# Routed mixture in half tiles, and the last batch's shared expert ahead of the experts

## What was changed

The list is now filled up by half tiles of 64 rows, so 80 tiles of 128 rows hold any routing: (8192/64 + 32)/2. The two halves of a tile may belong to different experts. Each gate, up and down product becomes two, one for each half, with 64 columns of TensorE's array each. The second half's weights are copied within SBUF ahead of use, the gate and up weights by ScalarE, the down weights by VectorE. A tile may load up to two experts' weights; the ring has eight buffers. One number for each tile holds both halves' expert, ring position and whether to load. The shared expert of the last batch is calculated in the first stage with the others, and the third stage has no TensorE work; the shared weights are no longer held through the second stage. The table of tiles is calculated for half tiles (not shown).

```diff
@@ -27,9 +27,11 @@
 TOK = NB * S
 TT = TOK // P
 
-TILES = TOK * TOP // P + EXPERTS
+PART = P // 2
+TILES = (TOK * TOP // PART + EXPERTS) // 2
 SLOTS = TILES * P
-WRING = 4
+WRING = 8
+RING_AT, FRESH_AT, NEXT_AT = 5, 8, 9
 LN_EPS = 1e-5
 SIM_EPS = 1e-6
 
...
         sb = lambda name, shape, dt=F32: ctx.enter_context(nc.sbuf_tensor(name, shape, dt))
         sem = signals(nc, ctx, DISPATCH_SIGNALS)
         ps = ctx.enter_context(nc.psum_tensor("ps_dispatch", [P, 8, 512], F32))
-        xT = sb("x5T_most", [P, KC, TOK - S])
+        xT = sb("x5T_rows", [P, KC, TOK])
         x = sb("x5_most", [P, TT - NT, E])
-        columns_of = lambda b: M.xT_last[:, :, :] if b == NB - 1 else xT[:, :, b * S:(b + 1) * S]
+        columns_of = lambda b: xT[:, :, b * S:(b + 1) * S]
         router = sb("router", [P, KC, EXPERTS])
         before = sb("before", [P, P])
         iota = sb("iota", [P, EXPERTS])
-        tile_no = sb("tile_no", [P, 3])
+        tile_no = sb("tile_no", [P, 4])
         ident = sb("ident_d", [P, P])
         ones = sb("ones_d", [P, P])
         sh = Held()
-        sh.gate, sh.up, sh.down, sh.ps, sh.sem = M.ws_gate, M.ws_up, M.ws_down, ps, sem
+        sh.gate = sb("ws_gate", [P, KC, FF])
+        sh.up = sb("ws_up", [P, KC, FF])
+        sh.down = sb("ws_down", [P, NF, E])
+        sh.ps, sh.sem = ps, sem
         logitsT = sb("logitsT", [P, S])
...
                     pe.wait_ge(sem["hidden_ready"], n * NF + NF + 2)
                     for j in range(NT):
                         down(n, j)
+                for f in range(NF):
+                    gate_up(NB - 1, f)
+                pe.wait_ge(sem["hidden_ready"], NB * NF + 2)
+                for j in range(NT):
+                    down(NB - 1, j)
...
                 silu(0, 7)
-                with act.Fori(1, NB - 1) as n:
+                with act.Fori(1, NB) as n:
...
                     for j in range(NT):
                         add_shared(n, j)
-
-
-EXPERT_SIGNALS = """w_loaded row_loaded0 row_loaded1 row_turned rowT_ready gu_psum silu_done h_rows h_turned hT_ready
+                dve.wait_ge(sem["shared_ready"], (NB - 1) * NT + 2)
+                for f in range(NF):
+                    hide(NB - 1, f)
+                dve.wait_ge(sem["scattered"], 16 * TT * TOP)
+                for j in range(NT):
+                    row = M.acc[:, TT - NT + j, :]
+                    shared_add(nc, dve, sh, NB - 1, j, row, row)
+
+
+EXPERT_SIGNALS = """w_loaded00 w_loaded01 w_loaded10 w_loaded11 gu_copied dn_copied row_loaded0 row_loaded1 row_turned rowT_ready gu_psum silu_done h_rows h_turned hT_ready
 y_psum y_ready y_stored0 y_stored1 ident_loaded""".split()
 PEEL = 4
 
...
         w_dn = sb("w_dn", [P, WRING, 2, E])
+        own_gu = sb("own_gu", [P, 2, KC, 2 * INNER])
+        own_dn = sb("own_dn", [P, 2, E])
         rows = sb("rows", [P, 2, E])
...
                     q = number(i, p)
-                    expert = sp.value_load(M.tile_info[0:1, bass.ds(q, 1)], min_val=0, max_val=EXPERTS - 1)
-                    at = sp.value_load(M.ring_at[1:2, bass.ds(q, 1)], min_val=0, max_val=WRING - 1)
-                    fresh = sp.value_load(M.tile_info[2:3, bass.ds(q, 1)], min_val=0, max_val=1)
-                    if later(i, WRING // 2):
-                        sp.wait_ge(sem["y_psum"], q - WRING + 1)
-                    if later(i, 1) or p:
-                        sp.wait_ge(sem["w_loaded"], 32 * (q - 1) + 32)
-                    new = fresh > 0
-                    sp.dma_start(w_gu[:, bass.ds(at, 1), :, :].rearrange("p a k n -> p (a k n)"),
-                                 T["w_gu"][bass.ds(expert, 1), :, :].rearrange("a p n -> p (a n)"), cond=new
-                                 ).then_inc(sem["w_loaded"], 16)
-                    sp.dma_start(w_dn[0:HALF_IN, bass.ds(at, 1), :, :].rearrange("p a k n -> p (a k n)"),
-                                 T["w_dn"][bass.ds(expert, 1), :, :].rearrange("a p n -> p (a n)"), cond=new
-                                 ).then_inc(sem["w_loaded"], 16)
+                    both = sp.value_load(M.tile_info[0:1, bass.ds(q, 1)], min_val=0, max_val=top)
+                    if later(i, WRING // 4):
+                        sp.wait_ge(sem["y_psum"], q - WRING // 2 + 1)
+                    for part in range(2):
+                        one = both // (1 << NEXT_AT) if part else both % (1 << NEXT_AT)
+                        expert, at, new = one % EXPERTS, one // EXPERTS % WRING, one // (EXPERTS * WRING) > 0
+                        if later(i, 1):
+                            sp.wait_ge(w_loaded[part][p], 32 * (i - 1) + 32)
+                        sp.dma_start(w_gu[:, bass.ds(at, 1), :, :].rearrange("p a k n -> p (a k n)"),
+                                     T["w_gu"][bass.ds(expert, 1), :, :].rearrange("a p n -> p (a n)"), cond=new
+                                     ).then_inc(w_loaded[part][p], 16)
+                        sp.dma_start(w_dn[0:HALF_IN, bass.ds(at, 1), :, :].rearrange("p a k n -> p (a k n)"),
+                                     T["w_dn"][bass.ds(expert, 1), :, :].rearrange("a p n -> p (a n)"), cond=new
+                                     ).then_inc(w_loaded[part][p], 16)
                 steps(sp, weights)
 
             @block.tensor
             def _(pe):
                 def ring(i, p):
-                    return pe.value_load(M.ring_at[1:2, bass.ds(number(i, p), 1)], min_val=0, max_val=WRING - 1)
+                    both = pe.value_load(M.tile_info[0:1, bass.ds(number(i, p), 1)], min_val=0, max_val=top)
+                    return (both >> RING_AT) & (WRING - 1)
 
                 def turn_rows(i, p):
                     pe.wait_ge(row_loaded[p], 16 * (i + 1))
...
                 def gate_up(i, p):
                     at = ring(i, p)
-                    pe.wait_ge(sem["w_loaded"], 32 * (number(i, p) + 1))
+                    pe.wait_ge(w_loaded[0][p], 32 * (i + 1))
+                    pe.wait_ge(sem["gu_copied"], number(i, p) + 1)
                     pe.wait_ge(sem["rowT_ready"], number(i, p) + 1)
                     if later(i, 1):
                         pe.wait_ge(sem["h_rows"], number(i, p) - 1)
                     for k in range(KC):
-                        last = nc.tensor.matmul(ps[:, 2 + p, 0:2 * INNER], rowsT[:, p, k, :],
-                                                w_gu[:, bass.ds(at, 1), k, :].rearrange("p a n -> p (a n)"),
-                                                start=(k == 0), stop=(k == KC - 1))
+                        nc.tensor.matmul(ps[0:PART, 2 + p, 0:2 * INNER], rowsT[:, p, k, 0:PART],
+                                         w_gu[:, bass.ds(at, 1), k, :].rearrange("p a n -> p (a n)"),
+                                         start=(k == 0), stop=(k == KC - 1), tile_position=(0, 0))
+                        last = nc.tensor.matmul(ps[PART:P, 2 + p, 0:2 * INNER], rowsT[:, p, k, PART:P],
+                                                own_gu[:, p, k, :], start=(k == 0), stop=(k == KC - 1),
+                                                tile_position=(0, PART))
                     last.then_inc(sem["gu_psum"], 1)
 
                 def turn_h(i, p):
...
                     pe.wait_ge(sem["hT_ready"], number(i, p) + 1)
+                    pe.wait_ge(sem["dn_copied"], number(i, p) + 1)
                     if later(i, 1):
                         pe.wait_ge(sem["y_ready"], number(i, p) - 1)
                     for c in range(2):
-                        last = nc.tensor.matmul(ps[:, 6 + p, :], hT[:, p, c, :],
-                                                w_dn[0:HALF_IN, bass.ds(at, 1), c, :].rearrange("p a n -> p (a n)"),
-                                                start=(c == 0), stop=(c == 1))
+                        nc.tensor.matmul(ps[0:PART, 6 + p, :], hT[:, p, c, 0:PART],
+                                         w_dn[0:HALF_IN, bass.ds(at, 1), c, :].rearrange("p a n -> p (a n)"),
+                                         start=(c == 0), stop=(c == 1), tile_position=(0, 0))
+                        last = nc.tensor.matmul(ps[PART:P, 6 + p, :], hT[:, p, c, PART:P], own_dn[0:HALF_IN, c, :],
+                                                start=(c == 0), stop=(c == 1), tile_position=(0, PART))
                     last.then_inc(sem["y_psum"], 1)
 
                 def step(i, p):
...
+
+                def copy_dn(i, p):
+                    both = dve.value_load(M.tile_info[0:1, bass.ds(number(i, p), 1)], min_val=0, max_val=top)
+                    at = (both >> (NEXT_AT + RING_AT)) & (WRING - 1)
+                    if later(i, 1) or p:
+                        dve.wait_ge(sem["y_psum"], number(i, p))
+                    dve.wait_ge(w_loaded[0][p], 32 * (i + 1))
+                    dve.wait_ge(w_loaded[1][p], 32 * (i + 1))
+                    nc.vector.tensor_copy(own_dn[0:HALF_IN, :, :].rearrange("p c n -> p (c n)"),
```

(97 more changed lines are left out.)

## The program it belongs to

```python
TOK, EXPERTS, TOP = 2048, 32, 4                  # E = 512, INNER = 192, FF = 1024
def _L1_ffn_ref(x, router_w, w_gate, w_up, w_down, ws_gate, ws_up, ws_down):
    shared = jax.nn.silu(x @ ws_gate) * (x @ ws_up) @ ws_down
    logits = x @ router_w
    probs = jax.nn.softmax(logits, axis=-1)
    topw, topi = jax.lax.top_k(probs, 4)
    topw = topw / jnp.sum(topw, axis=-1, keepdims=True)
    combine = zeros((T, 32)).at[arange(T)[:, None], topi].add(topw)
    g = jnp.einsum('th,ehi->eti', x, w_gate)
    u = jnp.einsum('th,ehi->eti', x, w_up)
    routed = jnp.einsum('eti,te,eih->th', jax.nn.silu(g) * u, combine, w_down)
    return shared + routed

x = layernorm(x + _L0_attn(x));  x = layernorm(x + _L0_xattn(x, ctx))
x = layernorm(x + _L0_ffn(x));   x = layernorm(x + _L1_attn(x))
x = layernorm(x + _L1_xattn(x, ctx));  x = layernorm(x + _L1_ffn(x))
```

## Where the time went without the edit

| what | before |
|---|---|
| median time of three runs | 2859.17 us |
| the profiled execution's own time | 2855.16 us |
| its span in the profile | 2853.4 us |
| TensorE busy over the span | 2519.3 us (88%) |
| stage with the shared expert of batches 0 to 2 | about 2000 to 2235 us of the span |
| 96 expert tiles | about 2240 to 2732 us |
| gathering stage | about 2738 to 2853 us |

### One profiled run, no edit

The page is one execution under the profiler, slowest core; times in us unless marked ns, Lnnn a source line. Parts: engine busy times, 40 slices in busy tenths (PEclk is TensorE's granted clock), DMA queues, the critical chain, the costliest instruction groups (busy, mean ns, idle before and its releaser), DMA issues. The chain is left out here.

```text
span 2853.4 us, 30761 instructions
## 1 busy us (share of the span) xinstructions
PE 2519.3 (88%) x9729; PEld 1129.8 (40%) x9730; DVE 1193.1 (42%) x1787; ACT 680.5 (24%) x1307; POOL 836.1 (29%) x876
## 2 busy tenths in 40 slices
PE   4469989989989768998998999797999899999987
PEld 1133343343444324334333433333444455555532
DVE  3846647648530336435523633521400122222237
ACT  1021131130121233263153344232000011111122
POOL 3716317327210323232221322110160122222245
PEclk7579989989989979798989989578999999999998
DMA  7401132041150100001000100005240356565346
GB/s 236 151 0 49 30 111 74 26 133 56 48 162 0 55 16 19 16 1 48 15 1 14 36 1 1 30 1 200 88 188 0 109 183 218 187 205 196 130 126 195
DMA packets 133301, 239.34 MB, mean 84 GB/s; under 512 B 12016, under 2 KB 64368, under 8 KB 133200
## 3 DMA queue, kind: packets, MB, share of 16 engines
q1 hardware_dynamic: 107600, 154.09, 16.7%
q0 software_dynamic: 25600, 83.91, 8.7%
HBM read 223.94 MB, written 88.21 MB: 109 GB/s over the span
## 5 line engine op out<-in xcount | busy, mean ns | idle before, releaser
L383 POOL TENSOR_TENSOR large<-xpT,dbc 128x512 f32<-128x512 f32 x224 | 291.9, 1333 | 86.7 <-DMA dbc<-delta_rows 62.8
L426 DVE TENSOR_TENSOR_SCAN large<-ps,large 128x512 f32<-128x512 f32 x256 | 290.9, 1196 | 36.1 <-POOL large L383 36.1
L2066 PE MATMUL ps_expert<-w_gu,rowsT 128*128 x768 | 267.6, 492 | 8.8 <-DMA w_dn<-in_w_dn 8.4
L911 PE MATMUL ps<-large,x_inT 128*128 128x512 f32 x384 | 196.6, 640 | 11.0 <-SPq L1575 10.1
L1146 DVE TENSOR_TENSOR sq<-sq 128x2048 f32<-128x2048 f32 (+1 forms) x64 | 95.5, 1492 | 226.7 <-POOL sq L1101 226.7
L2086 PE MATMUL ps_expert<-w_dn,hT_exp 96*128 x384 | 180.8, 592 | 0.6 <-DVE hT_exp L2125 0.6
L2066 PEld LDWEIGHTS ps_expert<-w_gu,rowsT 128*128 128x128 f32 x768 | 139.3, 191 | 88.3 <-issue 12.0
L266 PE MATMUL ps<-large,ones_at 128*32 128x512 f32 x512 | 82.1, 718 | 86.0 <-DVE large L426 86.0
L1476 DVE TENSOR_REDUCE most<-ps 128x2 f32<-128x256 f32 (+3 forms) x128 | 103.5, 823 | 126.4 <-PE ps L1258 126.1
L2162 POOL DMA_DIRECT2D expert_out<-y_exp x96 | 52.5, 547 | 354.0 <-ACT y_exp L2140 347.6
L1439 POOL TENSOR_SCALAR_AFFINE_SELECT eT<-eT 128x256 f32<-128x256 f32 x128 | 71.7, 560 | 253.2 <-ACT eT L1394 253.2
(11 more groups left out here) (279 smaller groups left out, 3853.5 us busy)
## 6 DMA issues: line engine op xcount, KB each, us to landing
w_gu<-in_w_gu SPq DMA_DIRECT2D x96, 768.0 KB
w_dn<-in_w_dn SPq DMA_DIRECT2D x96, 384.0 KB
expert_rows<-zeros SPq DMA_DIRECT2D x4, 6144.0 KB, 27.0
rows<-expert_rows POOLq DMA_DIRECT2D x96, 256.0 KB, 3.1
expert_out<-y_exp POOLq DMA_DIRECT2D x96, 256.0 KB, 2.5
dbc<-delta_rows SPq DMA_DIRECT2D x64, 256.0 KB, 3.2
x<-x SPq DMA_DIRECT2D x12, 1024.0 KB, 4.5
x_inT<-in_xT SPq DMA_DIRECT2D x4, 1024.0 KB, 7.1
```

The lines of the kernel that those rows point to most:

```text
L383: nc.gpsimd.tensor_tensor(A.u[:, i % RING, :], A.xpT[:, c, :], A.dbc[:, s % DRING, :], ALU.mult).then_inc(sem["product"], 1)
L426: nc.vector.tensor_tensor_scan(A.h[:, i % HRING, :], decay_ps[:, c, s:s + 1].to_broadcast([P, S]), A.u[:, i % RING, :], 0.0, ALU.mult, ALU ...
L911: last = nc.tensor.matmul(st.ps[:, n, :], st.xT_in[:, k, j * P:(j + 1) * P], st.w_qkv[:, k, n * E:(n + 1) * E], start=(k == 0), stop=(k == ...
L2066: last = nc.tensor.matmul(ps[:, 2 + p, 0:2 * INNER], rowsT[:, p, k, :], w_gu[:, bass.ds(at, 1), k, :].rearrange("p a n -> p (a n)"), start ...
```

## A guess before measuring

TensorE was taken to bound all three stages the change touches, the gathering stage being paced by GpSimd's transfers; 82 - 60 - 7 = 15 us slower gave 2874 us, range 2850 to 2925.

## Timing with the edit

Run time went up by 2.3%.

The changed kernel takes 2924.84 us, the median of four runs (2919.09 to 2927.03), against 2858.74 us for the kernel before, beside it: a ratio of 1.023, with a 95% interval of 1.0214 to 1.0246. It is 66 us slower.

What follows compares the result with a forecast made beforehand.

Steps and rivals of the forecast that it cites:

- The shared expert into a busy stage: First stage, TensorE busy 49.07 of 50 us: the last batch's 192 records at 0.43 us each add 82 us.
- The gathering stage: Last stage, paced by GpSimd's 64 transfers (89 us, which stay): VectorE loses 8.2 us of work, saving about 7 us.
- 80 tiles of 5.2 us: Expert stage: 80 tiles at 5.2 us (416 us) replace 96 at 4.96 us (476 us), saving 60 us.
- register loads and waits: Expert-stage tile, around ScalarE's copy: register loads and waits on both weight loads must fit into 0.3 us.
- A tile need not cost TensorE more: Expert stage: paired 64-column products run together, so a tile need not cost more; 16 fewer tiles would save 79 us.
- The way to the other side: Expert stage: copies hide entirely, tile stays 4.96 us, about 2855 us, not slower; chances 0.18 faster, 0.17 within 0.2%.

## Looking back

### Why the prediction was right in its direction and too small in its size

The prediction said slower, by 15 us: 82 added by the shared expert in the first stage, 7 saved at the end, 60 saved by fewer tiles. It was 66 us.

**The shared expert into a busy stage: +82 us. Right.** The argument was that TensorE is busy 49 of 50 us in that stage, so that 192 records of 0.43 us are simply added. The first stage grew by 84.5 us. This is the main cause of the measured outcome: the kernel with whole tiles and only the shared expert moved took 2937.35 us, 82 us more than the kernel before. That run holds the saving at the end too, so the forecast for it was 75; its ratio of 1.0258 to 1.0306 (74 to 87 us) allows both.

**The gathering stage: -7 us. Right.** From first gather to end it fell from 110.6 to 102.0 us. GpSimd's 64 transfers of 1.1 us, with 0.3 us between them, took 89 us as before; what got shorter is the rest behind the last of them, from 21.7 to 12.8 us.

**80 tiles of 5.2 us: -60 us. This is the step that failed.** The tile took 5.86 us, and the half tiles gave back 12 to 15 us. The mechanism that the prediction named, ScalarE's copy between the silu and the next product, is the one that acted; the term that was too small is the "register loads and waits" around it. The prediction had 0.33 us for the silu and 1.45 for the copy (measured: 1.48), and saw 0.3 us of room for that term; its 5.2 us per tile allow about 0.55 (5.2 less 0.33, 1.45 and the 2.86 from product to silu in the kernel before). The trace of the changed kernel has 1.13: 0.79 us on average between silu and copy, and 0.34 between the copy and the product. ScalarE reads the ring position from memory into a register and takes it apart, in its own queue, between the silu and the copy. With that read put ahead of the silu's wait, and nothing else changed, the gap fell from 0.79 to 0.12 us and the kernel to 2880.28 us, within 7 us of the forecast 2874. So 45 us of the missing 51 (41 by the ratios to the kernel before, which was measured beside each) hang on where one register read stands. Against whole tiles with the shared expert moved (2937.35 us), the half tiles with the early read save 57 us, close to the forecast 60.

**"A tile need not cost TensorE more": almost.** Two products of 64 columns do run side by side: eight pairs took 2.62 us, eight whole-width products 2.58. The prediction had read that from an earlier stage of the kernel before, where products in groups of 32 columns at a granted clock of 0.50 came every 0.24 us, and it held. But even with the copies left out and no other engine holding TensorE up, the tile took 5.31 us and not 5.00. With TensorE's own register reads left out as well it took 5.28, and there the seams between column-group products and transposes of whole width show the loss: 0.53 instead of 0.43 us from the last down product to the transposes, 0.49 instead of 0.44 to the next ones, 0.31 instead of 0.22 to the gate product, and 0.38 instead of 0.33 within it, 0.29 in all. The Trainium skill, in "TensorEngine Tiling (Array Packing)", section "Key Properties", says that changing the tiling mode drains the engine, while different tiles can load weights and multiply in parallel. The trace agrees with both: the seams lose 0.29 us per tile, and the pairs start 0.01 us apart.

The seams are not the only reason. With the copies left out, whole-width products and the register reads kept, the tile still took 5.27 us: the seams lose nothing there, but the gate product starts 0.42 us on average after the transposes of h, where the kernel before mostly has 0.22, because TensorE's queue is still at the read of the ring position and what follows from it. The two costs hide one another: with both of them the tile took 5.31. How much of the second is the read and how much the added waits behind it was not separated; a run with 80 tiles and neither cost was not made.

**What the range allowed for.** The time, 2924.84 us, lies inside the range of 2850 to 2925 us, 0.2 us below its upper end. No step of the prediction led to that end, so this is luck. The way to the other side that was named, copies that hide entirely with the tile at 4.96 us, did not come: the copies can be hidden, but the tile then took 5.28.

### What to carry to other kernels

Work that moves into a stage whose engine has no idle time costs its whole length, however well it is placed; first look whether the stage that it leaves was bound by it at all. When a new step is put into a loop between engines, count what its queue does ahead of it as well: a register read in the queue can cost as much as half the copy that it serves (0.79 us beside 1.48), and it belongs ahead of the wait, not behind it. And a fix that moves a step further forward runs into the next limit, here the arrival of its input, so move only the part that needs to move: with the whole copy moved ahead of the silu the kernel took 2890.82 us, with the read alone 2880.28.

Two changes in one can hide that one of them is good. The half tiles with the early read save 57 us, and the moved shared expert costs 82. Half tiles with the shared expert left where it was were not run, and whether all the buffers fit beside the shared weights was not tried; by these two differences such a kernel would take about 2800 us, an estimate.

### What the runs showed of the hardware that was not expected

- A register read in ScalarE's queue with the shift and mask behind it, directly behind an instruction, held the next one back by 0.79 us on average (0.51 to 1.35 us in single tiles); issued ahead of a wait it left 0.12 us.
- Next to transposes of the full array, products in column groups lose 0.29 us per tile at the seams, while inside the group two halves cost about as much as one product (2.62 us for eight pairs, 2.58 for eight products).
- Taking away one of two overlapping costs on TensorE's side, the register reads or the switch of width, moved the tile by 0.03 to 0.04 us only, from 5.31 to 5.28 and 5.27.
